# A Mamba and FFN kernel on one core: the engines' loop of four tiles written out as a straight program

**Profiler page.** How to read it: one execution, slowest core, us unless ns; L and a number is a source line. 1 busy time by engine, 2 the same in 40 slices (tenths; PEclk the granted TensorE clock), 3 DMA queues, 4 the chain that set the end, 5 groups by cost and what they waited for, 6 DMA issues and landing times.

```text
span 2668.1 us, 47045 instructions
## 1 busy us (share of the span) xinstructions
PE 2073.9 (78%) x11396; PEld 1274.9 (48%) x11396; DVE 2200.5 (82%) x4590; ACT 1850.4 (69%) x3061; POOL 1752.3 (66%) x2822
## 2 busy tenths in 40 slices
PE   1578888878878777887878878787887878887785
PEld 1334545545545444554545544454554555554444
DVE  1288898879889798998889889888988979999983
ACT  1577776767867776876767777676776777777772
POOL 0846676667667677666767757666766767776444
PEclk9689999999989999999999999999999999999997
DMA  4331232232223133123223213223222313322210
GB/s 99 58 59 40 49 60 50 42 57 54 42 53 57 32 59 57 39 52 57 48 44 58 53 38 59 45 44 58 54 42 54 56 33 59 58 51 41 50 29 8
DMA packets 96222, 133.30 MB, mean 50 GB/s; under 512 B 16781, under 2 KB 92301, under 8 KB 92622
## 3 DMA queue, kind: packets, MB, share of 16 engines
q1 hardware_dynamic: 96078, 131.93, 25.9%
HBM read 71.59 MB, written 58.72 MB: 49 GB/s over the span
## 4 chain that ended last, share of the span: by engine, by line
ACT 27%; issue 25%; DVE 22%; PE 18%; DVEq 1%; POOL 1%; ACTq 1%; DMA 0%; POOLq 0%; SPq 0%
DVE X L703 8%; DVE ah L698 7%; ACT dA L501 5%; PE G L342 4%; ACT dA L508 4%; PE Y L334 3%; PE X L325 3%; PE E L318 3%; ACT L542 2%; ACT hid L602 2%; DVE lb L790 2%; ACT kf L553 2%; ACT u L547 2%; ACT L484 1%; ACT ll L562 1%
## 5 line engine op out<-in xcount | busy, mean ns | idle before, releaser
L501 ACT ACTIVATE dA<-E 128x1024 f32<-128x1024 f32 x512 | 522.5, 1020 | 665.7 <-PE E L318 659.9
L698 DVE TENSOR_TENSOR ah<-X,dA 128x512 f32<-128x512 f32 (+1 forms) x1344 | 725.8, 560 | 179.2 <-issue 84.0
L703 DVE SCALAR_TENSOR_TENSOR X<-X,bs,ah 128x512 f32<-128x512 f32 (+1 forms) x1344 | 810.1, 624 | 40.6 <-PE X L325 4.7
L325 PE MATMUL X<-rw,selX 96*128 96x512 bf16 x1024 | 411.1, 402 | 442.3 <-DVE ah L698 438.8
L508 ACT ACTIVATE dA<-dA 128x1024 f32<-128x1024 f32 x512 | 543.8, 1062 | 9.1
L325 PEld LDWEIGHTS X<-rw,selX 96*128 96x128 bf16 x1024 | 102.1, 100 | 837.9 <-DVE ah L698 751.0
L895 POOL TENSOR_TENSOR cu<-cv 128x512 f32<-128x512 f32 x64 | 81.3, 1271 | 528.2 <-ACT u L547 527.6
L318 PE MATMUL E<-rw,selE 96*128 96x512 bf16 x1024 | 323.4, 399 | 4.8 <-ACT dA L501 2.5
L342 PEld LDWEIGHTS G<-x1T,wf 128*128 128x128 f32 x2048 | 273.2, 194 | 41.7 <-issue 14.8
L833 POOL TENSOR_SCALAR zt<-hid,turn 128x128 f32<-128x128 f32 x512 | 194.0, 379 | 147.6 <-ACT hid L602 110.4
L334 PE MATMUL Y<-ah,cz 128*32 128x512 f32 x2048 | 285.8, 631 | 0.0
(11 more groups left out here) (142 smaller groups left out, 3635.2 us busy)
## 6 DMA issues: line engine op xcount, KB each, us to landing
row_store<-parts SPq DMA_DIRECT2D x384, 128.0 KB, 2.3
rw<-row_store SPq DMA_DIRECT2D x192, 256.0 KB, 6.4
xn<-in_x SPq DMA_DIRECT2D x256, 32.0 KB
xk<-in_x SPq DMA_DIRECT2D x256, 32.0 KB
out<-ot SPq DMA_DIRECT2D x256, 32.0 KB
wf<-in_w SPq DMA_DIRECT2D x2, 1024.0 KB
rw<-a_parts SPq DMA_DIRECT2D x6, 256.0 KB, 9.6
win<-in_w_in SPq DMA_DIRECT2D x1, 1024.0 KB
```

The lines of the kernel that those rows point to most:

```text
L325: T.matmul(X[t % 2][:, :], selX[0:ROWS, :], rw[0:ROWS, j.slot(k, 2), strip(t), :], start=True, stop=True).then_inc(s_xb, 1)
L501: S.activation(flat(dA[:, t % ASTEPS:t % ASTEPS + 2, :]), E[:, :], ACT.Exp).then_inc(s_p1, 1)
L698: V.tensor_tensor(ah[:, t % ASTEPS, c], X[(t - 1) % 2][:, c], dA[:, t % ASTEPS, c], MUL).then_inc(s_ah, n)
L703: V.scalar_tensor_tensor(X[t % 2][:, c], X[t % 2][:, c], bs[:, j.slot(0, RING), t:t + 1], ah[:, t % ASTEPS, c], MUL, ADD).then_inc(s_h, n)
```

**Timings so far.**

| | before |
|---|---|
| median of 3 runs | 2667.74 us (2666.31 to 2669.62) |
| the profiled execution | 2669.91 us, span 2668.1 us |
| mean granted TensorE clock | 0.949 |
| VectorE busy | 2200.5 us (82%), 4590 instructions |
| TensorE busy | 2073.9 us (78%), 11396 matmuls |
| ScalarE busy | 1850.4 us (69%), 3061 instructions |
| GpSimd busy | 1752.3 us (66%), 2822 instructions |
| chain that ended last | ACT 27%, issue 25%, DVE 22%, PE 18% |
| instruction queues | 0.99 MB and 0.38 MB in 144 packets |

**Task.**

```python
def attn(hidden_states):                       # (8, 1024, 256), I = 512, N = 16, K = 4, R = 64
    proj = hidden_states @ in_proj_w.T
    hs, gate = proj[..., :I], proj[..., I:]
    u = silu(depthwise_conv(hs, conv_w, padding=(1, 2)) + conv_b)
    x_dbl = u @ x_proj_w.T
    dt, Bm, Cm = rmsnorm(x_dbl[..., :R]), rmsnorm(x_dbl[..., R:R + N]), rmsnorm(x_dbl[..., R + N:])
    dt = softplus(dt @ dt_proj_w.T + dt_proj_b)
    dA = exp(dt[..., None] * -exp(A_log))
    dBu = (dt * u)[..., None] * Bm[:, :, None, :]
    h_t = dA_t * h_(t-1) + dBu_t               # 1024 steps, one after the other
    y = einsum('lbin,bln->bli', h_seq, Cm) + u * D
    return (y * silu(gate)) @ out_proj_w.T

def ffn(x):
    hidden = x @ W1 + b1
    imag = w_imag * sin(theta + 0.1 * hidden)
    q = hidden + (cos(theta) * w_real + sin(theta) * w_imag) * imag * 0.1
    return relu(q) @ W2 + b2

x = layernorm(x + attn(x))
x = layernorm(x + ffn(x))
```

**Modification.**

`iterations`, which every engine calls for its sequence, has no loop any more: all 76 iterations, -8 to 67, are written out one by one. So no engine branches back, and every `Tiles` object has no register: what a wait wants and where a transfer goes are constants in each place. What is computed, in which order on each engine, and which semaphores are waited for stay the same.

```diff
 def iterations(eng, body):
 
-    for j in range(-AHEAD, BEHIND):
-        body(Tiles(None, j))
-    with eng.Fori(0, (TILES - AHEAD - BEHIND) // RING) as it:
-        for q in range(RING):
-            body(Tiles(it, BEHIND + q))
-    for j in range(TILES - AHEAD, TILES + BEHIND):
+    for j in range(-AHEAD, TILES + BEHIND):
         body(Tiles(None, j))
```

**Estimate beforehand.** The scan on VectorE was taken to set the pace in the loop. 2667.7 less 84.6 us for the branches gives 2583, with the register work 2578; 2580 us was forecast, range 2566 to 2600 us.

**After the run.** The edit saved 3.4% of the run time.

| | before | after |
|---|---|---|
| median | 2667.02 us (2664.48 to 2669.62, 4 runs) | 2575.93 us (2574.76 to 2576.65, 4 runs) |
| ratio | | 0.9658, 95% interval 0.9641 to 0.9675 |
| span of the profiled execution | 2668.1 us | 2574.2 us |
| instructions on record | 47045 | 40549 |
| mean granted TensorE clock | 0.949 | 0.971 |

The kernel became 91.1 us faster; 2580 us was forecast. The page of the kernel after: span, busy times, and the two instruction queues (packets, MB, share of 16 engines). The lines of this kernel have numbers lower by five, so L703 is L698 here, L698 is L693 and L719 is L714.

A forecast was written before the change was run, and what follows sets the result against it.

The forecast's parts named there:

- the branch back of the loop: VectorE's idle time before a round's first product: 12 branches at 7.05 us, 84.6 us, all on the path setting the end.
- The register work: In the 52 loop iterations: constants in place of register arithmetic may save 0.1 us each, at most some 5 us.
- The other side: Straight stream of 52 iterations: fetching beside full-rate transfers loses 1.8 us each, time about 2676 us; chance of slower 0.03.

**Why the prediction was right.**

**What it rested on.** It read 6.83 us of idle time on VectorE, before the first scan product of a new round, as the branch back of the loop, and counted 12 branches at 7.05 us, 84.6 us, all on the path that sets the end. That was right in the mechanism, and it is the main cause of the measured 91.1 us (2667.02 to 2575.93 us). With VectorE's sequence alone written out and the other four engines left in their loops, the kernel took 2583.63 us, 83.4 us less than before; with the loop put back on VectorE alone, in the straight kernel, it took 2648.74 us, 72.8 us more than without. The steps that cross the end of a round fell from 44.52 to 37.71 us (81.7 us in all), the steps right behind them from 38.24 to 37.74 us (6.0 us).

Two of its numbers agreed in part by luck. It set 12 times 7.0 us against the 84.0 us that VectorE's product waited for "issue"; of these 84.0 us the 12 stalls are 81.9, 6.55 to 7.05 each, and 2.16 us lie at 149 us, before the loop. And its 7.05 us a branch, taken from the length of the iterations, is the stall (6.64 us in the step that crosses the end of a round) and a slower step behind it (0.36 us), which it did not tell apart.

**Why VectorE and no other engine.** The prediction took the branch for the cause and did not ask which engine pays for it. Each of five engines branched back at the end of a round, and four had their next instruction within about 0.3 us; VectorE took 7.16 us. Its body has 669 instructions and was fetched again in each round; the others' (204, 241, 329, and 1582 on TensorE) were not. With a body of eight iterations, and so of twice the length, ScalarE went from 0.24 to 3.10 us, GpSimd from 0.26 to 2.70 us, SyncE from 0.30 to 2.76 us and TensorE from 0.27 to 3.80 us. So what costs is a branch to instructions that the engine no longer holds. TensorE's late first matmul of a round, 0.7 us behind VectorE's product, was a wait for that product: with VectorE straight it followed at once.

**The register work.** Constants in the waits were given at most some 5 us. The kernel in which only VectorE is straight is 7.7 us slower than the one in which all engines are (2583.63 and 2575.93 us), and its 52 steps from iteration 4 to 56 take 37.85 us for 37.75, 5.4 us in all. So the term was about right in size, but it lies with the loops of the other engines: VectorE, the engine that sets the pace, computed its registers at no cost to the scan, with most steps at 37.68 us while it alone looped. With only VectorE straight the steps over the end of a round were no longer than the rest (37.83 and 37.86 us), so it is spread over the round and not paid at the branch; that it is the register work was not tried by itself, nor which of the other four engines pays it.

**Nothing against it.** The other side was a straight stream that is fetched too slowly. From iteration 4 to 56 the straight steps take 37.75 us on average, as iterations 56 to 58 did when they were straight in the kernel before (37.77), and although the instruction queues carry 2.59 MB for 1.37 MB there is no idle time of VectorE's product that no semaphore explains.

**What is left.** 2580 us was forecast and 2575.93 us measured. Of the 93.9 us by which the profiled span shrank, 90.8 lie between iterations 4 and 56; some 1.9 us went before iteration 1 and 1.2 us in the last one. The first is hardly the change's: the kernels that kept a loop on all engines or on VectorE alone also reached their first multiply-add 1.8 to 2.6 us sooner than the kernel before did. The last no run isolates.

**Why one branch cost 7 us and another 4.** VectorE's branch took 7.16 us with 669 instructions in the body and 3.95 us with 1329. The difference lies ahead of the fetch: in the kernel before, the first instruction packet behind the branch starts 3.7 to 4.4 us after it, with the body of eight the first of any engine 0.9 to 1.0 us. It goes with the kernel's own transfers. SyncE issues three loads of 256 KB from `row_store` close to VectorE's branch. These are its rows in the kernel before (VectorE's branch at 419.4 us), in the kernel with only VectorE looping (416.0 us, its first round) and in that with the body of eight (569.4 us):

```profile
418.73 1.26 SPq L269 DMA_DIRECT2D rw<-row_store  x3
```

```profile
416.13 1.77 SPq L273 DMA_DIRECT2D rw<-row_store  x3
```

```profile
570.01 2.30 SPq L270 DMA_DIRECT2D rw<-row_store  x3
```

In the kernel before, the first load is issued 0.7 us ahead of each of the 12 branches, and from 0.5 us behind the branch until the fetch has got through the 16 DMA engines are full with data. With only VectorE looping, ten of the 12 branches have the same order and took 6.7 to 7.3 us; in one the loads came 0.3 us later, and it took 5.15 us; in one they came behind the branch, its packet started after 1.0 us and it took 3.19 us. With the body of eight, where SyncE itself comes back late, the loads are issued 0.6 to 0.9 us behind VectorE's branch every time. So some 3 us of each stall of 7 us is, by all 29 such branches on record, time in which the fetch stands behind data. No run moved the loads by themselves, so this is argued and not shown.

**What to carry to other kernels.**

An idle time that no semaphore explains, in front of the first instruction of a loop's body and as often as the loop goes round, is likely the branch. If the engine sets the pace, the sum of these idle times is about what you save by writing the loop out: here 81.9 us of idle time, and 83.4 us saved. Look at each engine's count of instructions in the body before writing everything out: here one engine of five had its body fetched again in every round, and writing out that one alone gave 83.4 of 91.1 us. A longer body is no cure by itself, since the other engines then pay as well, but with fewer rounds it gave 65 us here. Look also at which transfers are issued just ahead of the branch: the same branch took 3.19 us in the one round in which the large loads came behind it.

**What the runs showed of the hardware.**

A branch back cost next to nothing, 0.24 to 0.30 us, where the body was not fetched again, and took 2.7 to 7.2 us where it was.

During the stall TensorE's clock fell: its granted clock was 1.00 from 400 to 420 us, 0.82 from 420 to 427 us, where it stood almost idle for want of VectorE's product, and 0.73 from 427 to 435 us, a mix of the 2.4 and 1.2 GHz levels. The X matmul went from 0.39 us to the 0.61 us of the row at 427.67 us:

```profile
419.35 0.39 PE L325 MATMUL X<-rw,selX 96*128 96x512 bf16 x1 [1.44 <-DVE ah L698]
```

In the step over the end of a round this cost the scan nothing that shows: it was 6.64 us longer than the other steps, with 6.83 us of VectorE's idle time in it. In the step behind, a longer stretch at the lower level goes with a longer step: in seven of the 12 rounds of the kernel before, the lower level ended within 12.3 us of VectorE's branch, and that step took 37.8 to 37.9 us; in the other five it lasted until 13.8 to 14.4 us, and the step took 38.7 to 39.0 us. With the body of eight, three of the five stalls were followed by the lower level and a step of 38.6 to 38.8 us, two by none and a step of 37.9 us. That is about 1 us in five rounds, most of the 6.0 us that the steps behind gained. No run changed the clock alone.
